# Delta-rule stage: where TensorE sums the squares, and where VectorE updates the third state

**Profiler page.** The page is one execution under the profiler, slowest core; times in us unless marked ns, Lnnn a source line. Parts: engine busy times, 40 slices in busy tenths (PEclk is TensorE's granted clock), DMA queues, the critical chain, the costliest instruction groups (busy, mean ns, idle before and its releaser), DMA issues. The chain is left out here.

```text
span 5147.5 us, 181702 instructions
## 1 busy us (share of the span) xinstructions
PE 3917.7 (76%) x73332; PEld 3125.4 (61%) x73332; DVE 2955.5 (57%) x8172; ACT 1770.9 (34%) x4061; POOL 2631.0 (51%) x3000
## 2 busy tenths in 40 slices
PE   4679973664068888888888888888886679588695
PEld 2434453564047776676667676666774479477595
DVE  5832277755556565666556566656665655488723
ACT  4722231442023333333333333333333134211163
POOL 2310017614546665666666666666664242477644
PEclk8989986886579999999999999999998889799797
DMA  0030003663000000000000000000000056200154
GB/s 22 2 138 0 0 3 103 190 179 117 22 15 14 11 13 11 13 11 11 14 11 14 11 14 11 14 11 13 12 14 9 18 206 230 88 1 1 61 187 125
DMA packets 129704, 249.35 MB, mean 48 GB/s; under 512 B 24672, under 2 KB 60656, under 8 KB 127344
## 3 DMA queue, kind: packets, MB, share of 16 engines
q1 hardware_dynamic: 98224, 178.93, 10.9%
q0 software_dynamic: 16384, 33.59, 2.1%
q10 hardware_dynamic: 14400, 26.22, 1.4%
HBM read 178.89 MB, written 59.77 MB: 46 GB/s over the span
## 5 line engine op out<-in xcount | busy, mean ns | idle before, releaser
L2597 POOL TENSOR_TENSOR e_kd<-e_kd,e_tail 128x512 f32<-128x512 f32 x325 | 368.7, 1134 | 593.9 <-PE psum L2709 593.6
L2739 PE MATMUL psum<-e_T,e_N 64*64 64x32 f32 x10400 | 403.5, 228 | 70.9 <-remote 34.5
L2739 PEld LDWEIGHTS psum<-e_T,e_N 64*64 64x64 f32 x10400 | 364.5, 141 | 100.7 <-issue 100.1
L2709 PE MATMUL psum<-e_kd,e_k 64*64 64x64 f32 x10400 | 395.7, 228 | 29.8 <-DVE e_AT L3127 28.5
L729 POOL DMA_INDIRECT m_back<-m_rows_out,m_idx x256 | 253.0, 988 | 301.0 <-DMA m_rows_out<-m_out 175.2
L2709 PEld LDWEIGHTS psum<-e_kd,e_k 64*64 64x64 f32 x10400 | 360.5, 142 | 38.5 <-issue 38.4
L3133 DVE COPY e_Z<-psum 64x256 f32<-64x256 f32 x325 | 135.9, 418 | 397.5 <-PE psum L2739 395.6
L3022 ACT ACTIVATE e_T<-psum 128x256 f32<-128x256 f32 x325 | 125.6, 387 | 633.7 <-PE psum L2760 633.7
L723 POOL DMA_INDIRECT rows_in<-xn,m_idx x256 | 257.6, 1006 | 143.0 <-issue 76.2
L840 PE MATMUL psum<-m_rowsT,m_w 128*128 128x128 f32 x2304 | 317.6, 297 | 3.1 <-DVE m_h L1145 2.3
L2760 PE MATMUL psum<-e_Z,e_TT 64*64 64x32 f32 x8320 | 297.9, 222 | 26.0 <-DVE e_Z L3133 20.4
(11 more groups left out here) (464 smaller groups left out, 10727.9 us busy)
## 6 DMA issues: line engine op xcount, KB each, us to landing
m_w<-in_m_w SPq DMA_DIRECT2D x88, 516.0 KB, 5.6
m_w<-in_m_w SPq DMA_DIRECT2D x224, 129.0 KB
m_rows<-rows_in SPq DMA_DIRECT2D x100, 256.0 KB, 3.9
m_rows_out<-m_out ACTq DMA_DIRECT2D x100, 256.0 KB, 2.3
m_w<-in_m_w SPq DMA_DIRECT2D x88, 259.0 KB, 3.7
e_w<-in_e_w SPq DMA_DIRECT2D x66, 321.0 KB, 3.0
rows_in<-xn SPq DMA_DIRECT2D x6, 2048.0 KB, 23.3
m_wd<-in_m_wd SPq DMA_DIRECT2D x3, 2048.0 KB, 7.9
```

The costliest lines, as they stand in the source:

```text
L2597: return g.tensor_tensor(both_odd(dst[:], m), both_odd(src[:], m), gate.unsqueeze(1).broadcast_to((P, 2, nb, m)), ALU.mult)
L2709: r = pe.matmul(c.psum[half(h), G_, chunk(u)], keys[half(h), chunk(u)], both_odd(gated[half(h), :, chunk(u)], 1 << l), start=True, stop=True)
L2739: r = pe.matmul(c.psum[half(1 - h), Z_, u * HC:(u + 1) * HC], N[half(h), l - 1, chunk(u)], even(T[half(h), chunk(u)], 1 << l), start=True, ...
```

**Timings so far.**

| what | value |
|---|---|
| median of 3 runs | 5147.61 us (5144.82 to 5152.27) |
| profiled execution: its time | 5149.61 us |
| profiled execution: its span | 5147.5 us |
| TensorE matmul busy | 3917.7 us, 76% |
| VectorE busy | 2955.5 us, 57% |
| GpSimd busy | 2631.0 us, 51% |
| ScalarE busy | 1770.9 us, 34% |
| mean granted TensorE clock | 0.892 of full speed |

**Reference program.**

```python
q = q / (norm(q, axis=-1) + EPS)          # 16 heads of width 64
k = k / (norm(k, axis=-1) + EPS)
alpha = sigmoid(h @ alpha_w + alpha_b)
beta = sigmoid(h @ beta_w + beta_b)
def step(s, inp):                         # one token
    s = s * at[..., None]
    u = einsum('bhd,bhdv->bhv', kt, s)
    s = s + bt * (kt[..., None] * (vt - u)[..., None, :])
    out = einsum('bhdv,bhd->bhv', s, qt)
```

**Modification.** In TensorE's list `square_sums` goes from ahead of the second T products to behind `project_gate(0)`. In VectorE's list `state(2)` goes from behind `norms` to ahead of it. The lists of ScalarE, GpSimd and SyncE stay.

```diff
@@ -2954,9 +2954,9 @@
                 project_k()
                 from_state(2)
                 z_and_gram(2)
-                square_sums()
                 t_step(2)
                 project_gate(0)
+                square_sums()
                 solve(2)
                 z_and_gram(3)
                 state_and_output(2)
@@ -3254,8 +3254,8 @@
                 sums_in()
                 transposed(2)
                 z_copy()
+                state(2)
                 norms()
-                state(2)
                 masked(4, gr_fwd)()
                 residual(3)
                 key_scales(0)
```

**After the run.** Change in run time: +1.8%.

The kernel after takes 5251.68 us in the median of 8 runs, where the kernel before took 5150.56 us beside it. The ratio is 1.0182, with a 95% interval of 1.0163 to 1.0201: 1.8% slower.

A forecast was written before the change was run, and what follows sets the result against it. TensorE's nearly full list was taken as the bound, so its waits count. solve(3) starts 1.8 us later, less the 0.56 us wait before z_and_gram(4): about 1.24 us a pass, 81 us over 65 passes, giving 5228 us, range 5190 to 5258.

The forecast's parts named there:

- a gain of at most 0.99 us a pass: TensorE ahead of from_state(3): its 0.99 us wait for VectorE's third state goes, then is lost ahead of solve(3).
- 0.41 us of later T products: TensorE's second T products: 0.41 us later, taken off the 0.99 us won in the strongest case for a faster kernel.
- the second T products start 2.57 us after ScalarE's squares: TensorE's second T products, now first, need ScalarE's Z copy, ending at 2726.60; they start near 2726.77, not at once.
- The square sums were put at 4.67 us: TensorE's square sums, behind T products and gate, start near 2728.87, 2.5 us later than before.
- the residual at 12.2 to 12.5: VectorE's residual(3), behind norms that wait for GpSimd's power, comes at 2736.4 to 2736.7 where it was 2734.19.
- `solve` of the fourth block at 12.65: TensorE's solve(3) needs residual(3): it can start near 2736.85, not at 2735.05, 1.8 us later.
- a wait of 0.52 us ahead of the next Z product: TensorE's 0.56 us wait before z_and_gram(4) was to take up part of solve(3)'s 1.8 us delay.
- What is left is about 1.24 us per pass, and behind it TensorE's list is full again: TensorE from z_and_gram(4) on: about 1.24 us lost per pass, 81 us over 65 passes, with nothing more behind.
- The rival: Norms have unseen slack, the delay stays hidden: 0.58 us times 65, 38 us faster, 5110 us; chance of faster 0.08.

**Why the prediction was right, and where its sum was short.**

The change is 1.8% slower (5251.68 us against 5150.56, about 101 us); forecast were 5228 us, 81 us slower than the 5147.61 us known then, in a range of 5190 to 5258. Direction, mechanism and range held; the loss per pass was mis-sized.

**The main cause** is the new place of the square sums in TensorE's list. They feed a chain over three engines: VectorE adds them, GpSimd takes a power that lasts 2.90 us, VectorE makes norms of it, and behind the norms in VectorE's list stands the residual that TensorE's `solve` of the fourth block needs. Before, the power ended just when VectorE was done with other work. Now the square sums start 2.9 us later in the pass, the norms wait 1.52 us for the power, and TensorE stands 2.08 us ahead of that `solve` where it did not wait before. With the order of the change kept and the power replaced by an addition of 0.23 us, which leaves out the square root, that wait was 0.17 us and the kernel took 5130.49 us, 0.9942 of before (0.9925 to 0.9960). The same replacement in the kernel before gave 0.9989 (0.9977 to 1.0001). So the power is hidden in the one order and in full view in the other.

**The two halves pull against each other.** The prediction took the state's update ahead of the norms as a gain of at most 0.99 us a pass, and the square sums as the loss. With the update alone moved, the kernel took 5086.62 us (ratio 0.9846); with the square sums alone moved, 5375.97 us (ratio 1.0424). Both together give 1.0182. Moving the state's update is a real gain that moving the square sums more than takes away, and the loss is worst where the state's update too stands behind the late norms.

**The moved square sums have two prices, and the power is only the larger.** Against the kernel with the state's update alone moved (5086.62 us), the one that has the square sums moved as well, but an addition in place of the power, took 44 us more, 0.67 us a pass. There TensorE waits 1.39 us for ScalarE's Z copy ahead of the second T products; with the sums in their old place it waited 0.75 us ahead of them, and they filled the time until the copy was there. From that kernel to the change itself the ratio to before goes from 0.9942 to 1.0182, about 124 us or 1.9 us a pass: the price of the power on the chain. The prediction had the first price as 0.41 us of later T products.

**Point by point, in a pass at full clock.** The prediction had the second T products start 2.57 us after ScalarE's squares; it was 2.79 us, as TensorE did not follow ScalarE's copy within 0.17 us. The square sums were put at 4.67 us and came at 5.03; the residual at 12.2 to 12.5 and came at 12.51; `solve` of the fourth block at 12.65 and came at 12.94, against 10.85 before. So it was 2.1 us late and not 1.8. Of this, a wait of 0.52 us ahead of the next Z product (`z_and_gram(4)`) took up a part, as the prediction said: that product was 1.6 us late, where 1.24 was forecast.

**The term that was mis-sized is the last one: "What is left is about 1.24 us per pass, and behind it TensorE's list is full again".** The stage grew by 97 us over 65 passes, 1.49 us each; among passes at full clock the median grew by 1.93 us (35.25 us in 21 passes, 37.18 us in 8). Over those passes, the median start of `z_and_gram(4)`, counted from the squares, is 1.57 us later, so some 0.4 us more are lost behind it, where the prediction had nothing. What stands in the trace there is an overlap of two instructions. GpSimd's carry of the keys (L2591) used to end 0.05 us before VectorE scaled the keys by beta (L3198):

```profile
2738.62 0.62 POOL L2591 TENSOR_TENSOR e_k<-e_k,e_tail 128x256 f32<-128x256 f32 x1
2739.29 0.69 DVE L3198 SCALAR_TENSOR_TENSOR e_kqn<-e_kn,e_be 128x512 f32<-128x512 f32 x1
```

Now the carry is later by more than the scaling, the two run at the same time, and both are longer: 1.07 and 1.31 us, where they took 0.62 and 0.69 us. Over the stage the VectorE instruction rose from 692 to 939 ns in the mean:

```profile
L3198 DVE SCALAR_TENSOR_TENSOR e_kqn<-e_kn,e_be 128x512 f32<-128x512 f32 x62 | 42.9, 692 | 9.0
```

```profile
L3198 DVE SCALAR_TENSOR_TENSOR e_kqn<-e_kn,e_be 128x512 f32<-128x512 f32 x59 | 55.4, 939 | 8.6
```

The first row is of before, the second of after (last columns: busy us, mean ns, idle us before). The Trainium skill ("SBUF — State Buffer", section "Who interferes with whom") says that a VectorE instruction with two SBUF inputs contends with a GpSimd instruction that reads SBUF. The trace agrees: both inputs of this one lie in SBUF, and it is long just where the GpSimd instruction overlaps it.

The overlap does not come from the square sums. With the state's update alone moved, the kernel that is faster than before, the same VectorE instruction took 1060 ns in the mean; with the square sums alone moved it took 693 ns. So it comes with the state's update ahead of the norms and takes back part of that gain: there `z_and_gram(4)` starts 1.06 us earlier in a pass at full clock, but the median pass is only 0.55 us shorter. That the overlap makes the whole of these 0.5 us, and of the 0.4 us above, is not shown: no run takes it away alone.

**The clock belongs to the account and was not in the sum.** TensorE's granted clock over the stage fell from 0.96 to 0.94 with the change, to 0.92 with the square sums alone, and rose to 0.97 with the state's update alone. In the 0.92 case a stretch of 5 us behind a 3.11 us wait was granted 0.50, and a product that took 1.08 us took 1.97. By kernel:

| kernel | mean pass | passes at full clock, of 65 | their median |
|---|---|---|---|
| before | 37.10 us | 21 | 35.25 us |
| the change | 38.60 us | 8 | 37.18 us |
| the state's update alone | 36.07 us | 31 | 34.70 us |
| the square sums alone | 40.41 us | 0 | none |
| the change, an addition for the power | 36.53 us | 39 | 35.26 us |

For the change, passes at full clock grew by 1.93 us in the median and the mean pass by 1.49, so the loss does not need the lower clock. Passes with a stretch at the low level became more (57 and not 44), but grew less, from 37.86 to 38.77 us in the mean. This is a piece of luck for the forecast: 65 passes with the loss of those at full clock would have made 125 us, and 5273 us lies outside the range. Why the loss is smaller in the other passes is open. The Trainium skill ("TensorE: Matmul & The Clock Gate", section "Why this matters for your kernels") warns of idle gaps between bursts of matmuls as what brings the clock down; the clocks here agree in direction, as the waits of 2.08 and 3.11 us went with 0.94 and 0.92. Those waits are not all of it: before the change, where the waits in question are of 0.75 and 0.99 us, 44 passes had a low stretch too.

**The rival.** The prediction gave 0.08 to a faster kernel; its strongest case was that the norms have slack of their own, so that the power's delay stays hidden, with 5110 us. The waits of VectorE for the power, 88.1 us in the stage where none of any size stood before, rule it out.

**What to carry to other kernels.**

A filler that sits in a full engine's list is not free to move because its own engine has nothing to wait for: follow its result through the other engines' lists, and see what urgent work stands behind its consumer. Here 2.9 us of start time went into a chain with next to no slack, and an urgent residual stood at its end. Look also at what the filler filled: moved away, it left TensorE waiting for a copy, which cost 0.67 us a pass even with the power off the chain. An update that only waits behind the consumer of a slow chain is worth pulling ahead of it, alone: that half was 1.5% faster.

**What the runs showed of the hardware.**

GpSimd's power over 128x16 elements takes 2.90 us; an addition over the same elements takes 0.23 us. A VectorE instruction with both inputs in SBUF took 0.69 us alone and 1.31 us beside a GpSimd instruction, which itself went from 0.62 to 1.07 us. A wait of TensorE can cost more than itself where it is followed by work at half clock: the square sums moved alone put `from_state` 2.77 us off, and a pass became 3.3 us longer in the mean; behind the wait the granted clock was 0.50.
